# Cross attention of a decoder: steps in groups of two, unrolled, one bank for the weighted sums

## What was changed

The batches are unrolled for every engine, with addresses and waits as constants. TensorE now works in groups of two steps: the scores of two steps, a maxima pair, the weighted sums of the two steps before, and another maxima pair; four of the 24 places for a pair in a batch are left free for the reciprocals, and four pairs are made a batch earlier. The low products take all 128 rows: the low parts move to the rows 64 to 127, the shift to the rows 0 and 1, and the rows between are filled with zeros by GpSimd. The weighted sums of both halves use one bank, which ScalarE empties instead of VectorE, and the sums of the exponentials use another; the weights are taken from the context tiles directly and no longer staged. The rest of the diff renames the counters accordingly.

```diff
             def _(pool):
+                pool.memset(k.kv_h1[0:DL, :], 0.0).then_inc(blanked, 1)
                 pool.wait_ge(tables, 32)
...
-                dve.memset(k.kv_h1[DL:DL + 2, :], 1.0).then_inc(cleared, 1)
-
-                dve.memset(k.kv_h1[0:DL, B * L:], 0.0).then_inc(cleared, 1)
+                dve.wait_ge(blanked, 1)
+                dve.memset(k.kv_h1[0:2, :], 1.0).then_inc(cleared, 1)
+
+                dve.memset(k.kv_h1[DL:2 * DL, B * L:], 0.0).then_inc(cleared, 1)
                 dve.memset(k.kv_hl[:, B * L:], 0.0).then_inc(cleared, 1)
...
-                    dve.tensor_copy(k.kv_h1[0:DL, at], k.kv_hl[0:DL, at])
+                    dve.tensor_copy(k.kv_h1[DL:2 * DL, at], k.kv_hl[DL:2 * DL, at])
...
-        at = (slice(0, DL), slice(4 * n, 4 * n + 4), bass.ds((2 * i + j) * S, S))
-        dve.scalar_tensor_tensor(k.q_l[at], k.banks[0:DL, bank, 0:NT].rearrange("p (b s) -> p b s", b=4), scale,
+        at = (slice(DL, 2 * DL), slice(4 * n, 4 * n + 4), bass.ds((2 * i + j) * S, S))
+        dve.scalar_tensor_tensor(k.q_l[at], k.banks[DL:2 * DL, bank, 0:NT].rearrange("p (b s) -> p b s", b=4), scale,
                                  k.q_hh[at], ALU.mult, ALU.subtract).then_inc(self.sem["low"], 1)
...
+            @block.gpsimd
+            def _(pool):
+                pool.memset(k.q_l[0:DL, :, :], 0.0).then_inc(sem["blank"], 1)
...
+GROUPS_OF_TWO = STEPS // 2
-
-
-def top_pairs_of(s):
-
-    if s < 10:
-        return (s,)
-    return (10, 11) if s == 10 else (s + 1,) if s < 19 else ()
-
-
-TURN = 20
-SUMS = (4, 16)
-OUTPUT = 13
+EARLY_PAIRS = 4
+NO_TOPS = ((3, 1), (4, 1), (9, 0), (10, 0))
+TURN = 9
+SUM_OF_LAST, SUM_OF_FIRST = 3, 9
+OUTPUT = 7
+
+
+def tops_slots():
+
+    order = [(g, x) for g in range(GROUPS_OF_TWO) for x in range(2) if (g, x) not in NO_TOPS]
+    late = [slot for slot in order if slot[0] < TURN]
+    early = [slot for slot in order if slot[0] >= TURN]
+    table = {slot: (1, EARLY_PAIRS + n) for n, slot in enumerate(late)}
+    table.update({slot: (2, n) for n, slot in enumerate(early)})
+    return table
+
+
+TOPS_SLOTS = tops_slots()
...
-                place_shift(0, 1)
-                with sp.Fori(1, B) as b:
-                    place_shift(b, b + 1)
 
             @block.gpsimd
             def _(pool):
-                pool.sem_inc(sem["paired"], 2)
-
-                def stage(b, t):
-                    pool.wait_ge(sem["weighted"], SLOTS + STEPS * b - LT + t + 1)
-                    pool.tensor_copy(kv[:, t, :], k.kv_tok[:, b, t, :]).then_inc(sem["staged"], 1)
-
-                def add_two(b, n):
-                    pool.wait_ge(sem["exped"], STEPS * b + 2 * n + 4)
-                    if not (is_first(b) and n < 2):
-                        pool.wait_ge(sem["quaded"], 2 * QUADS * b + n // 2)
+                def add_two(n):
+                    pool.wait_ge(sem["exped"], 2 * n + 2)
+                    if n >= 2:
+                        pool.wait_ge(sem["quaded"], n // 2)
                     pool.tensor_tensor(pair[:, n % 2, :], weights_of(2 * n), weights_of(2 * n + 1), ALU.add)\
                         .then_inc(sem["paired"], 1)
 
-                def add_four(b, m):
-                    u = 2 * b + m // QUADS
-                    pool.wait_ge(sem["paired"], 2 + STEPS // 2 * b + 2 * m + 2)
-                    if not (is_first(b) and m < QUADS):
-                        pool.wait_ge(sem["joined"], 2 * u)
+                def add_four(m):
+                    pool.wait_ge(sem["paired"], 2 * m + 2)
+                    if m >= QUADS:
+                        pool.wait_ge(sem["joined"], 2 * (m // QUADS))
                     pool.tensor_tensor(quad[:, m % QUADS, :], pair[:, 0, :], pair[:, 1, :], ALU.add)\
                         .then_inc(sem["quaded"], 1)
 
-                def batch(b):
-                    for m in range(2 * QUADS):
-                        add_two(b, 2 * m)
-                        add_two(b, 2 * m + 1)
-                        add_four(b, m)
-                        if not is_last(b) and m > QUADS:
-                            for t in range(4 * (m - QUADS) - 4, 4 * (m - QUADS)):
-                                stage(b + 1, t)
-                    if not is_last(b):
-                        for t in range(LT - 4, LT):
-                            stage(b + 1, t)
-                pool.tensor_copy(kv[:, :, :], k.kv_tok[:, 0]).then_inc(sem["staged"], LT)
-                batches(pool, batch)
+                for m in range(2 * QUADS * B):
+                    add_two(2 * m)
+                    add_two(2 * m + 1)
+                    add_four(m)
...
@@ -1096,10 +1088,9 @@
 
                 def top_pair(b, p):
 
+                    pe.wait_ge(sem["tops_used"], tops_before(b) + p)
                     if p == 0:
                         pe.wait_ge(sem["shifted"], b)
-                    else:
...
-                def scores(b, s):
-                    half, t, bank = s // LT, s % LT, 2 * (s % 2)
-                    pe.wait_ge(sem["exped"], STEPS * b + s + 1)
+                def scores(u):
+                    b, s = u // STEPS, u % STEPS
+                    half, at, bank = s // LT, b * L + s % LT * P, 2 * (s % 2)
+                    if u >= 2:
+                        pe.wait_ge(sem["exped"], u - 1)
                     if s == 0:
                         pe.wait_ge(sem["shift_in"], 32 * b + 32)
-                    at = bass.ds(b * L + t * P, P)
                     for c in range(2):
-                        pe.matmul(k.banks[:, bank + c, 0:NT], k.kv_hl[:, at], queries(k.q_hh, b, half, c),
+                        pe.matmul(k.banks[:, bank + c, 0:NT], k.kv_hl[:, at:at + P], queries(k.q_hh, b, half, c),
                                   start=True, stop=False)
                     for c in range(2):
-                        ins = pe.matmul(k.banks[:, bank + c, 0:NT], k.kv_h1[:, at], queries(k.q_l, b, half, c),
+                        ins = pe.matmul(k.banks[:, bank + c, 0:NT], k.kv_h1[:, at:at + P], queries(k.q_l, b, half, c),
                                         start=False, stop=True)
                     ins.then_inc(sem["scored"], 1)
 
-                def weigh(b, s):
-                    half, t = s // LT, s % LT
-                    weights = weights_of(s)
-                    pe.wait_ge(sem["exped"], STEPS * b + s + 3)
-                    if half == 0:
-                        pe.wait_ge(sem["staged"], LT * b + t + 1)
-                    if t == 0 and not is_first(b):
-                        pe.wait_ge(sem["recip"], CHUNKS * (2 * b + half - 1))
+                def weigh(u):
+                    b, t = u // STEPS, u % LT
+                    weights = weights_of(u)
+                    pe.wait_ge(sem["exped"], u + 1)
+                    if t == 0 and u >= LT:
+                        pe.wait_ge(sem["raw"], u // LT)
                     for c in range(2):
-                        ins = pe.matmul(k.banks[DL * c:DL * (c + 1), 4 + half, 0:NT], kv[:, t, :],
+                        ins = pe.matmul(k.banks[DL * c:DL * (c + 1), 4, 0:NT], k.kv_tok[:, b, t, :],
                                         weights[:, c * NT:(c + 1) * NT], start=t == 0, stop=t == LT - 1)
                     ins.then_inc(sem["weighted"], 1)
 
...
                 def total(b, half):
 
                     u = 2 * b + half
-                    pe.wait_ge(sem["raw"], u + 1)
                     pe.wait_ge(sem["joined"], 2 * u + 2)
-                    if half == 0 and not is_first(b):
+                    if half:
+                        pe.wait_ge(sem["recip"], CHUNKS * u)
+                    elif b >= 1:
                         pe.wait_ge(sem["added"], b)
                     for c in range(2):
...
-                def batch(b):
-                    for s in range(STEPS):
-                        if s + 1 < STEPS:
-                            scores(b, s + 1)
-                        elif not is_last(b):
-                            scores(b + 1, 0)
-                        if not is_last(b):
-                            for p in top_pairs_of(s):
-                                top_pair(b + 1, p)
-                            if s == TURN:
-                                turn_tops(b + 1)
-                        if s == SUMS[0] and not is_first(b):
-                            total(b - 1, 1)
-                        if s == OUTPUT and not is_first(b):
-                            output(b - 1)
-                        if s == SUMS[1]:
-                            total(b, 0)
-                        weigh(b, s)
 
                 for t in range(QT):
                     first_tops(t)
                 turn_tops(0)
-                scores(0, 0)
-                batches(pe, batch)
+                for p in range(EARLY_PAIRS):
+                    top_pair(1, p)
+                scores(0)
+                scores(1)
+                for b in range(B):
+                    for g in range(GROUPS_OF_TWO):
+                        u = STEPS * b + 2 * g
```

(221 more changed lines are left out.)

6 lines of the change are left out of this document (1 added, 5 removed).

## The program it belongs to

```python
q_r = jnp.einsum('bshq,hqr->bhsr', q_big, W_qr)
k_r = jnp.einsum('bld,hdr->bhlr', kv_r, W_kr)
scores = jnp.einsum('bhsr,bhlr->bhsl', q_r, k_r)
attn = jax.nn.softmax(scores, axis=-1)
ctx_c = jnp.einsum('bhsl,bld->bhsd', attn, kv_r)
ctx_lat = jnp.einsum('bhsd,hkd->bhsk', ctx_c, w_kc_kv)
ctx = ctx_lat.transpose(0, 2, 1, 3).reshape(Bv, Sv, H * K)
return ctx @ Wo.T
...
x = x + _L1_xattn_ref(_layernorm(x, axis=-1), ctx_512, ...)
```

## Where the time went without the edit

| | before |
|---|---|
| time, median of 3 | 3146.44 us (3146.08 to 3146.45) |
| the profiled execution | 3147.68 us, span 3145.9 us |
| granted TensorE clock, mean of the span | 0.913 |
| TensorE products busy | 2662.1 us (85%) |
| VectorE busy | 1854.6 us (59%) |
| GpSimd busy | 1189.8 us (38%) |
| ScalarE busy | 1063.9 us (34%) |
| TensorE busy in 550 to 600 us (inside layer 0's cross attention) | 48.61 of 50 us, clock 1.00 |
| VectorE, GpSimd, ScalarE busy in that stretch | 33.10, 34.26, 18.91 us |

### Its profile

One profiled execution on the slowest core, in us unless ns is written; L12 is line 12 of the kernel. 1 busy time (PEld: TensorE's weight loads), 2 busy tenths in 40 slices (PEclk: granted clock), 3 DMA queues, 4 the chain that ended last, 5 costly groups with the idle time before them and its releaser, 6 DMA issues. The chain is left out here.

```text
span 3145.9 us, 45681 instructions
## 1 busy us (share of the span) xinstructions
PE 2662.1 (85%) x13734; PEld 1358.8 (43%) x13734; DVE 1854.6 (59%) x2885; ACT 1063.9 (34%) x1723; POOL 1189.8 (38%) x899
## 2 busy tenths in 40 slices
PE   2889899996998989799998798899899995840778
PEld 2555233333554756233333455664333332420555
DVE  5544566663665556666663665566666653468456
ACT  2333333333443322233333343321333342410333
POOL 1200567673000324376766001143667673006210
PEclk9979999997999989899999799898999997865879
DMA  2011000000221011000000110010000001101001
GB/s 60 14 43 55 1 1 0 0 0 29 60 61 41 0 60 39 1 1 0 0 0 9 51 60 18 27 52 21 1 0 0 0 0 38 44 5 21 11 20 51
DMA packets 68462, 70.61 MB, mean 22 GB/s; under 512 B 33808, under 2 KB 49773, under 8 KB 67921
## 3 DMA queue, kind: packets, MB, share of 16 engines
q1 hardware_dynamic: 68376, 69.52, 7.6%
HBM read 66.65 MB, written 2.69 MB: 22 GB/s over the span
## 5 line engine op out<-in xcount | busy, mean ns | idle before, releaser
L1199 ACT ACTIVATE L_xattn_pr<-banks 128x800 f32<-128x800 f32 x528 | 441.8, 837 | 794.3 <-PE banks L1122 762.6
L1214 DVE TENSOR_REDUCE L_xattn_top<-banks 128x2 f32<-128x964 f32 (+1 forms) x420 | 477.4, 1137 | 374.9 <-PE banks L1086 374.9
L1055 POOL TENSOR_TENSOR L_xattn_pair<-L_xattn_pr 128x800 f32<-128x800 f32 x240 | 455.3, 1901 | 335.0 <-ACT L_xattn_pr L1199 329.6
L1135 PE MATMUL banks<-L_xattn_pr,L_xattn_kv 128*64 128x400 f32 x2112 | 470.6, 524 | 0.0
L1086 PE MATMUL banks<-kv_hl,L_xattn_q_hh 128*128 (+1 forms) x936 | 279.6, 384 | 48.8 <-DVE L_xattn_top L1214 26.4
L1119 PE MATMUL banks<-L_xattn_q_hh,kv_hl 128*128 (+1 forms) x1152 | 297.9, 340 | 11.1 <-DMA L_xattn_q_l<-L_xattn_shift 11.1
L1063 POOL TENSOR_TENSOR L_xattn_quad<-L_xattn_pair 128x800 f32<-128x800 f32 x144 | 271.2, 1883 | 67.9 <-DVE L_xattn_whole L1248 59.7
L1122 PE MATMUL banks<-L_xattn_q_l,kv_h 66*128 (+1 forms) x1152 | 292.0, 334 | 0.0
L362 POOL COPY L_attn_q_st<-L_attn_qT 128x100 f32 (+1 forms) x48 | 12.9, 268 | 655.5 <-ACT L_attn_kT L321 504.2
L1119 PEld LDWEIGHTS banks<-L_xattn_q_hh,kv_hl 128*128 (+1 forms) x1152 | 66.1, 98 | 370.4 <-issue 269.1
L1491 PE MATMUL banks<-L_ffn_src_h,L_ffn_gu_h 128*128 128x400 f16 x584 | 198.0, 339 | 14.4 <-DVE L_ffn_src_l L1640 14.4
(11 more groups left out here) (265 smaller groups left out, 4730.6 us busy)
## 6 DMA issues: line engine op xcount, KB each, us to landing
L_ffn_gu<-in_L_ffn_gu SPq DMA_DIRECT2D x73, 256.0 KB, 2.5
L_xattn_raw<-in_L_xattn_raw SPq DMA_DIRECT2D x48, 384.0 KB, 3.0
L_ffn_dn<-in_L_ffn_dn SPq DMA_DIRECT2D x65, 128.0 KB, 2.0
L_xattn_rkr<-in_L_xattn_rkr SPq DMA_DIRECT2D x48, 80.0 KB, 2.9
ctx_raw<-in_ctx SPq DMA_DIRECT2D x8, 352.0 KB
L_attn_wo<-in_L_attn_wo SPq DMA_DIRECT2D x4, 256.0 KB, 4.5
L_ffn_expert_of<-in_L_ffn_expert_of SPq DMA_DIRECT2D x1, 1024.0 KB, 6.5
L_ffn_wd<-in_L_ffn_wd SPq DMA_DIRECT2D x1, 1024.0 KB, 4.5
```

The source lines that it names most:

```text
L1055: pool.tensor_tensor(pair[:, n % 2, :], weights_of(2 * n), weights_of(2 * n + 1), ALU.add)\
L1135: ins = pe.matmul(k.banks[DL * c:DL * (c + 1), 4 + half, 0:NT], kv[:, t, :], weights[:, c * NT:(c + 1) * NT], start=t == 0, stop=t == LT - 1)
L1199: act.activation(weights_of(s)[0:m, :].rearrange("p (c n) -> p c n", c=2), k.banks[0:m, 2 * (s % 2):2 * (s % 2) + 2, 0:NT], ACT.Exp).then_ ...
L1214: dve.tensor_reduce(top3[:, 2 * p:2 * p + n], k.banks[:, 6:6 + n, 0:TOP], X, ALU.max)\
```

## Expected

TensorE was taken to set the pace in the three cross-attention loops; 3146 - 99 (72 for grouping, 27 for waits) + 27 (other VectorE waits) + 10 (start) = 3084 us, 8 in 10 between 3035 and 3130.

## On the chip

The kernel now needs 1.0% more time.

The changed kernel took 3180.35 us (median of 4, 3175.13 to 3181.97) against 3146.26 us: 1.0104 of the time before, 95% interval 1.0088 to 1.0120. It became slower by 34 us where 62 us less were forecast.

What follows compares the result with a forecast made beforehand.

Steps and rivals of the forecast that it cites:

- VectorE and ScalarE have slack: In the three cross-attention loops TensorE sets the pace, one step after another ending with its products; the other two engines have time to spare.
- 10 us of delay for the maxima: In the loops, 10 us more where VectorE's joins and reciprocals stand between a maxima pair's reduction and the next pair.
- The sum for TensorE: Cross-attention groups: 0.15 us from back-to-back pairs plus 0.10 for one switch fewer, 0.25 us x 12 x 24 = 72 us saved.
- TensorE's waits for reductions, 27 us: In the loops, TensorE's wait at the maxima's double pair, about 1.3 us per batch, vanishes as pairs are spread: 27 us saved.
- 27 us of other waits for VectorE: In the loops, added cost: 17 us for maxima pairs awaiting reduction, and 10 more for joins and reciprocals in between.
- The maxima pairs: Behind two steps of scores, a pair must be reduced before the next: 0.1 us x 8 x 21 = 17 us added.
- The strongest way to the other side: In the loops, reductions queue behind joins and reciprocals; 420 maxima pairs each hold TensorE 0.4 us, 168 us, about 3250; slower overall 0.10.
- The start: +10 us: At the kernel's start VectorE's 9.76 us fill waits for a GpSimd fill of like length, adding 10 us.
- The query stages' fills: In the query stages, the fills should hide; no cost was put on them.

## Afterwards

### Why the prediction was wrong

**The main cause.** The forecast was 3084 us; the changed kernel took 3180.35 us, against 3146.26 before. The change moved VectorE's second join of each half (it adds up the sums of the exponentials that GpSimd has made) later. Before, VectorE made it when TensorE had issued the scores of the next half up to its step 4; in the groups of two it comes in the groups 2 and 8, when TensorE has issued them up to step 7. The join frees GpSimd's three buffers of sums of four. GpSimd waited for it 362.6 us instead of 59.7, up to 11 us at a time; the exponentials waited for GpSimd's pair sums, and TensorE waited 81.3 us for exponentials, after which its clock fell to 1.2 GHz for a few microseconds at some of these waits. With the two joins alone moved back to an earlier place, the kernel took 3077.28 us: 103 us less than the changed kernel, and 70 less than the kernel before. In the two profiled executions, 93 us apart, TensorE's idle time in the three loops fell by 74 us with that, and the busy time of the same products, at a higher granted clock, by 22 us.

**The step that failed: "VectorE and ScalarE have slack".** Slack of busy time was taken for slack of order. GpSimd's work in the loop was not named at all, and the joins were priced as 10 us of delay for the maxima, not as what releases another engine. The chain was there to be read: the page before already had GpSimd idle for 59.7 us on VectorE's join, the waits of the loop had the exponentials on GpSimd's pairs (5.3 us between 350 and 650 us), and the diff moves the join in the direction that lengthens both. Waits of GpSimd of up to 3.0 us reach no one (with the joins moved earlier, TensorE's wait for exponentials was 0.3 us); they became eleven. A smaller term was missing too: the four maxima pairs that are made ahead of each loop, which lengthen the stretch ahead of the scores by 13.8 us in the three layers.

**The sum for TensorE was right in its main term.** Half of the switches between full-width fp16 and half-width fp32 products were forecast to save 0.25 us for each of 288 groups, 72 us. An undisturbed group of the changed kernel with two maxima pairs takes 3.85 us against 4.04 for two steps; with one pair, or none, the grouping saves about 0.26. The Trainium skill, page "TensorEngine Tiling (Array Packing)", section "Key Properties", says that a change of the tiling mode drains TensorE; the rows agree (a weighted sum pair before scores takes 0.82 us, a pair followed by another 0.72), though they can't tell this from the change of type. With the joins moved earlier and TensorE in single steps the kernel took 3179.38 us, 102 us more than with groups: TensorE's products were busy 75 us longer in the three loops, and it was idle 24 us longer.

With the joins moved earlier the whole forecast, 62 us less, would have come out as 70 less, and that is partly luck. TensorE's waits for reductions, 27 us, were forecast to vanish; they were 26.4 us before, and with the joins moved earlier 18.3 us in the loops and 11.3 us at the four pairs ahead of them. That they stayed did no harm to the sum, because 27 us of other waits for VectorE were set against them.

**The maxima pairs.** They were expected to wait about 0.1 us behind two steps of scores; the changed kernel's timeline shows 0.06 to 0.07 (a pair begins at 606.93 where the scores leave room at 606.86). The strongest way to the other side, about 3250 us, was named as maxima that hold TensorE because reductions queue behind joins. It named the right engine and the wrong victim: in the changed kernel maxima waited 21.0 us for reductions, scores 81.3 for exponentials.

**The start: +10 us, as forecast.** GpSimd's fill of 9.79 us stands ahead of VectorE's 9.76, and VectorE's first product moved from 27.30 to 36.87 us. The query stages' fills, 11.19 us each on GpSimd, hid: the stretch from one cross attention's last output to the next one's first transpose was 535.3 and 482.6 us before, 532.0 and 480.5 after.

**What the buffers alone explain.** With six buffers of sums of four instead of three and the joins left late, the kernel took 3114.37 us, 66 us below the changed kernel, and TensorE no longer waited for exponentials. Most of the other 37 us of the 103 come from where the second join runs: beside GpSimd's additions one lasted 2.13 us, ending 0.85 us after GpSimd's, and alone 0.98; the reduction behind it came late, and TensorE was idle 29 us longer in the three loops than with the joins moved earlier. The remaining 8 us were not traced. The Trainium skill, page "SBUF — State Buffer", section "SBUF: two separate sides", says that a VectorE operation with two inputs from SBUF and a GpSimd operation that reads SBUF exclude each other for a whole instruction. The trace agrees: the join ends about its own length (0.98 us) after the addition.

### What to carry to other kernels

When a change delays an operation of an engine "with slack", follow what its completion releases, engine by engine, up to the buffers that TensorE needs; busy shares say nothing of it, and the wait of an idle engine in the profile (59.7 us here) is the place where it can grow. A regrouping of TensorE's order moves every place in the other engines' orders that was tuned to it: count their lateness in steps of the new order. And a wait that is taken away by more buffers can leave a collision that the wait had prevented: moving the late operation gained 103 us, hiding it 66.

### What the hardware showed that was not expected

TensorE's idleness of 2.7 us was followed by some microseconds at 1.2 GHz, which added 1.7 us; in the changed kernel's three loops the granted clock was 0.98, and 0.99 to 1.00 with the joins moved earlier. With low products of 66 rows instead of 128 and the same waits it was 0.96 to 0.97, although at the same clock the products themselves followed each other at the same distance, and the kernel took 3185.67 us, 5 us more than the changed kernel in spite of a start that was 10 us shorter. Which property of the 66-row products goes with it stays open.
